# Token table by one-hot products, and one weight transfer per tile in two mixture-of-experts stages

**Trace summary.** One profiled execution on the slowest core, in us unless ns is written; L12 is line 12 of the kernel. 1 busy time (PEld: TensorE's weight loads), 2 busy tenths in 40 slices (PEclk: granted clock), 3 DMA queues, 4 the chain that ended last, 5 costly groups with the idle time before them and its releaser, 6 DMA issues. The chain is left out here.

```text
span 1338.3 us, 24694 instructions
## 1 busy us (share of the span) xinstructions
PE 970.7 (73%) x8739; PEld 875.3 (65%) x8739; DVE 373.1 (28%) x922; ACT 396.9 (30%) x1010; POOL 352.3 (26%) x532
## 2 busy tenths in 40 slices
PE   5782109999999838999980798389999985249930
PEld 4672108898898737888870687368888874239830
DVE  2223400111011124445322000236566544200015
ACT  1110004444443413556530233133443420002210
POOL 0310450000000033433114000335544432320025
PEclk9776559999999966999995799689999996569975
DMA  6796128888888800000001788000000000049852
GB/s 180 181 225 156 29 71 273 276 282 274 279 280 268 277 28 17 18 14 11 2 1 37 232 284 279 28 5 5 9 8 5 1 1 0 18 140 291 270 171 59
DMA packets 59812, 166.85 MB, mean 125 GB/s; under 512 B 11261, under 2 KB 33126, under 8 KB 53608
## 3 DMA queue, kind: packets, MB, share of 16 engines
q1 hardware_dynamic: 48872, 136.72, 31.9%
q0 software_dynamic: 10880, 29.32, 8.3%
HBM read 140.31 MB, written 25.68 MB: 124 GB/s over the span
## 5 line engine op out<-in xcount | busy, mean ns | idle before, releaser
L841 PE MATMUL ps<-hid,wB 128*128 128x128 f32 x1216 | 144.5, 277 | 6.5 <-ACT hid L887 6.0
L841 PEld LDWEIGHTS ps<-hid,wB 128*128 128x128 f32 x1216 | 138.7, 192 | 12.5 <-ACT hid L887 12.2
L725 PE MATMUL ps<-t_ident,xin 128*128 128x128 f32 x78 | 24.7, 316 | 120.2 <-DMA xin<-slots_in 120.2
L733 PE MATMUL ps<-xT,wA 128*128 128x128 f32 x744 | 100.3, 284 | 0.4 <-DMA wA<-e_a 0.3
L733 PEld LDWEIGHTS ps<-xT,wA 128*128 128x128 f32 x744 | 95.6, 200 | 1.0 <-issue 0.9
L725 PEld LDWEIGHTS ps<-t_ident,xin 128*128 128x128 f32 x78 | 11.1, 143 | 128.8 <-DMA xin<-slots_in 117.9
L935 POOL DMA_DIRECT2D slots_out<-yo x38 | 20.6, 542 | 257.9 <-DVE yo L918 252.7
L646 POOL DMA_INDIRECT slots_in<-H,slot_of x64 | 63.7, 996 | 93.2 <-DVEq L706 74.6
L1033 PE MATMUL ps<-wB,hid 128*128 128x192 f32 x408 | 75.5, 335 | 8.9 <-ACT hid L1055 7.6
L1805 POOL TENSOR_TENSOR big<-big 128x392 f32<-128x392 f32 x48 | 51.4, 1092 | 95.1 <-DVE big L1872 94.6
L1033 PEld LDWEIGHTS ps<-wB,hid 128*128 128x128 f32 x408 | 65.6, 190 | 13.6 <-issue 7.1
(11 more groups left out here) (253 smaller groups left out, 1952.0 us busy)
## 6 DMA issues: line engine op xcount, KB each, us to landing
wB<-e_b SPq DMA_DIRECT2D x40, 1028.0 KB, 6.8
wA<-e_a SPq DMA_DIRECT2D x40, 576.0 KB, 4.8
wA<-e_a SPq DMA_DIRECT2D x41, 384.0 KB, 6.5
wB<-e_b SPq DMA_DIRECT2D x18, 675.0 KB, 4.7
wB<-e_b SPq DMA_DIRECT2D x20, 576.0 KB, 4.9
wC<-e_c SPq DMA_DIRECT2D x39, 224.5 KB, 3.2
xin<-slots_in SPq DMA_DIRECT2D x84, 96.0 KB, 5.7
slots_out<-yo POOLq DMA_DIRECT2D x72, 96.0 KB, 3.8
```

The lines of the kernel that those rows point to most:

```text
L725: pe.transpose(ps[:, bank, 0:SLOT], x[:, 0:128], ident[:, :])
L733: pe.matmul(out_of(m), w[:, m * 128:(m + 1) * 128], x[:, 0, :], start=(m < 2), stop=False, skip_group_check=True)
L841: mm = pe.matmul(h2_at(m), w2[:, k, m * 128:(m + 1) * 128], hid[u][:, k, :], start=(k == 0 and m == 0), stop=(k == 3), skip_group_check=True)
```

**Starting point.**

| | before |
|---|---|
| time, median of 3 | 1335.69 us |
| the profiled execution's own time | 1340.09 us |
| span of its profile | 1338.3 us |
| TensorE matmul busy | 970.7 us (73%) |
| TensorE weight load busy | 875.3 us (65%) |
| VectorE, ScalarE, GpSimd busy | 373.1, 396.9, 352.3 us |
| mean granted TensorE clock | 0.85 of full speed |
| DMA moved | 166.85 MB, mean 125 GB/s |

**Reference program.**

```
h = patches(x) + position                       # 1568 x 192
for layer in 0, 1, 2, 3:
    h = norm(h + attention_layer(h))
    logits = h @ gate                           # layers 0, 1, 3
    p = softmax(logits)
    layer 0: 32 experts, 2 per token, 192-512-512-64-192, gelu
    layer 1:  9 experts, 1 per token, 192-768-192, gelu, biases (one of the 9 is a pass-through)
    layer 3:  8 experts, 1 per token, 192-768-192, relu
    h = norm(h + sum_k coef_k * expert_k(h))
```

**Patch.**

- `slots_in` is gone. The rows of H are stored in token order to `h_rows` by plain transfers, as they are made. A table `row_of` (which token stands at slot s of tile t) is made on the core: for each token a one-hot row over the 128 places in a tile, and a row over the tiles that holds the token's number at its tile; TensorE multiplies the two and sums over all tokens. The expert stage gathers its tiles from `h_rows` by this table with an indirect DMA on GpSimd's queue, and its output stores in `experts` go out on SyncE's queue.
- `route` becomes `routing`, part of the expert stage's own blocks, with scratch that isn't in the weight buffers. SyncE starts the weight loads once the table of experts is known.
- In `experts` the weights of both layers lie side by side in DRAM and in SBUF (`wAB`) and are loaded by one transfer with one semaphore, issued for tile t+2 behind the store of tile t.
- The last pair of tiles is taken out of the loop in all three expert stages, and tiles past the end are not loaded or computed.

```diff
-        slots_in = dram("slots_in", [(TMAX + 8) * SLOT, D])
+        h_rows = dram("h_rows", [NTOK, D])
+        rows_at = h_rows.rearrange("(t p) n -> p t n", p=TR)
+        rows_stored = nc.alloc_semaphore("rows_stored")
...
-        wA = [sb(f"wA{u}", [128, FF + FF // 2]) for u in range(2)]
-        wB = [sb(f"wB{u}", [128, 2056]) for u in range(2)]
+        W_FIRST = FF + FF // 2
+        wAB = [sb(f"wAB{u}", [128, W_FIRST + 2056]) for u in range(2)]
+        wA = [w[:, 0:W_FIRST] for w in wAB]
+        wB = [w[:, W_FIRST:] for w in wAB]
...
+                    def store_rows(i, l):
+                        hold(sp, S[l]["kept"], i + 2)
+                        tiles = ds((i * 2 + l) * CT, CT)
+                        sp.dma_start(rows_at[:, tiles, :], H[:, tiles, :]).then_inc(rows_stored, 16)
...
-                        for w in slots:
-                            for n in range(parts):
-                                pool.dma_start(w[ds(i * parts + n, 1)].rearrange("o p n -> (o p) n"),
-                                               common[0:64, 0:NT, :].rearrange("p t n -> p (t n)")).then_inc(cleared, 16)
+                        for n in range(parts):
+                            pool.dma_start(slots[ds(i * parts + n, 1)].rearrange("o p n -> (o p) n"),
+                                           common[0:64, 0:NT, :].rearrange("p t n -> p (t n)")).then_inc(cleared, 16)
...
-                    for k in range(K):
-                        pool.wait_ge(slots_known, k + 1)
-                        for t in range(NT):
-                            pool.indirect_dma_start(slots_in, bass.IndirectOffsetOnAxis(slot_of[:, k, t:t + 1], 0),
-                                                    H[:, t, :], None).then_inc(scattered, 16)
-                    pool.wait_ge(scattered, 16 * K * NT)
...
+                for k in range(K):
+                    for h in range(2):
+                        pe.wait_ge(slot_hot, piece(k, h) + 1)
+                        if (k, h) in by_vector:
+                            pe.wait_ge(last_hot, 1)
+                        else:
+                            pe.wait_ge(tile_hot, piece(k, h) + 1)
+                        for t in range(HT):
+                            mm = pe.matmul(ps[0:SLOT, LIST, 0:T1], slot_at(k, h)[:, t, :], tile_at(k, h)[:, t, :],
+                                           start=(k == 0 and h == 0 and t == 0), stop=(k == K - 1 and h == 1 and t == HT - 1))
+                mm.then_inc(listed_ps, 1)
...
+            def hot_tiles(eng, k, h, made):
+                for t in range(HT):
+                    o = h * HT + t
+                    ins = eng.tensor_scalar(tile_at(k, h)[:, t, :], tab["tile_start"][:, 0:T1], high[k][:, o:o + 1],
+                                            tab["token_no"][:, o:o + 1], ALU.is_equal, ALU.mult)
+                ins.then_inc(made, 1)
+
+            def place_pool(pool):
+                for k in range(K):
+                    hold(pool, picked, k + 1)
+                    for h in range(2):
+                        if (k, h) not in by_vector:
+                            hot_tiles(pool, k, h, tile_hot)
...
+                def pick(k):
+                    ch.link(dve.tensor_tensor(cand, hot[k], at_slot, ALU.mult))
+                    ch.link(dve.tensor_reduce(slot_f[k], cand, AX, ALU.add))
+                    ch.link(dve.tensor_copy(slot_of[:, k, 0:NT], slot_f[k]))
+                    ch.link(dve.tensor_scalar(low_i[k], slot_of[:, k, 0:NT], SLOT - 1, None, ALU.bitwise_and))
+                    ch.link(dve.tensor_copy(low[k], low_i[k]))
+                    dve.tensor_tensor(high[k], slot_f[k], low[k], ALU.subtract).then_inc(picked, 1)
+                    hold(dve, picked, k + 1)
+
+                def hot_slots(k, h):
+                    dve.tensor_tensor(slot_at(k, h), bc(tab["slot_no"][:, :].unsqueeze(1), [TR, HT, SLOT]),
+                                      bc(low[k][:, part(h)].unsqueeze(2), [TR, HT, SLOT]), ALU.is_equal).then_inc(slot_hot, 1)
+
+                pick(0)
+                hot_slots(0, 0)
+                hot_slots(0, 1)
+                if K == 2:
+                    pick(1)
+                    hot_slots(1, 0)
+                    hot_tiles(dve, 1, 1, last_hot)
+                    hot_slots(1, 1)
...
+                dve.wait_ge(listed_ps, 1)
+                dve.tensor_copy(row_of[:, 0:T1], ps[0:SLOT, LIST, 0:T1]).then_inc(listed, 1)
...
+        def gather_rows(r, x_in, x_ps, listed, copied):
+
+            def gather_tile(pool, u, index):
+                pool.indirect_dma_start(xin[u][:, :], None, h_rows, bass.IndirectOffsetOnAxis(index, 0)).then_inc(x_in[u], 16)
+
+            def first_rows(pool):
+                hold(pool, rows_stored, (r + 1) * NCH * 16)
+                hold(pool, listed, 1)
+                for t in range(4):
+                    if t >= 2:
+                        hold(pool, x_ps, t - 1)
+                    gather_tile(pool, t % 2, row_of[:, t:t + 1])
+
+            def next_rows(pool, t, u):
+
+                hold(pool, x_ps, t - 1)
+                pool.tensor_copy(row_next[u][:, :], row_of[:, ds(t, 1)]).then_inc(copied, 1)
+                hold(pool, copied, t - 3)
+                gather_tile(pool, u, row_next[u][:, 0:1])
+
+            return first_rows, next_rows
...
                 @block.sync
                 def _(sp):
-                    n = steps(sp)
+                    hold(sp, tables_made, 1)
+                    last = before_last(sp)
 
                     def piece(name, t):
                         e = sp.value_load(exp_of[0:1, ds(t, 1)], min_val=0, max_val=E - 1)
                         return d[name][ds(e, 1)].rearrange("o p n -> (o p) n")
 
-                    def load_x(t, u):
-                        sp.dma_start(xin[u][:, :], slots_in[ds(t * SLOT, SLOT), :]).then_inc(x_in[u], 16)
-
-                    def load_a(t, u):
-                        sp.dma_start(wA[u][:, :], piece(f"e{r}_a", t)).then_inc(wa_in[u], 16)
-
-                    def load_b(t, u):
-                        sp.dma_start(wB[u][:, 0:WB], piece(f"e{r}_b", t)).then_inc(wb_in[u], 16)
-
-                    load_x(0, 0)
-                    load_a(0, 0)
-                    load_x(1, 1)
-                    load_b(0, 0)
-                    load_a(1, 1)
-                    load_b(1, 1)
-                    hold(sp, x_ps, 1)
-                    load_x(2, 0)
-                    hold(sp, x_ps, 2)
-                    load_x(3, 1)
-                    hold(sp, h1_ps, 1)
-                    load_a(2, 0)
-                    with sp.Fori(0, n) as i:
+                    def load_w(t, u):
+                        sp.dma_start(wAB[u][:, 0:W_ALL], piece(f"e{r}_w", t)).then_inc(w_in[u], 16)
+
+                    def store_y(t, u):
+                        hold(sp, y_made, t + 3)
+                        sp.dma_start(slots_out[ds(t * SLOT, SLOT), :], yo[u][:, :]).then_inc(y_out[u], 16)
+
+                    for u in range(2):
+                        sp.sem_inc(y_out[u], 16)
+                    load_w(0, 0)
+                    load_w(1, 1)
+                    with sp.Fori(0, last) as i:
                         for u in range(2):
                             t = i * 2 + u
-                            hold(sp, x_ps, t + 3)
-                            load_x(t + 4, u)
-                            hold(sp, h1_ps, t + 2)
-                            load_a(t + 3, 1 - u)
-                            hold(sp, y_made, t + 3)
-                            load_b(t + 2, u)
-
-                    hold(sp, wb_in[0], n * 16 + 16)
-                    hold(sp, wb_in[1], n * 16 + 16)
-                    hold(sp, wa_in[0], n * 16 + 32)
-                    hold(sp, wa_in[1], n * 16 + 16)
-                    hold(sp, x_in[0], n * 16 + 32)
-                    hold(sp, x_in[1], n * 16 + 32)
+                            store_y(t, u)
+                            load_w(t + 2, u)
+                    for u in range(2):
+                        store_y(last * 2 + u, u)
+                    for u in range(2):
+                        hold(sp, y_out[u], last * 16 + 32)
...
                     def first_layer(t, u, nth, ahead=True):
                         pe.wait_ge(xT_made, t + 1)
-                        pe.wait_ge(wa_in[u], nth * 16)
+                        pe.wait_ge(w_in[u], nth * 16)
                         split_first(pe, wA[u], xT[u], FF, lambda m: h1_at(u, m)).then_inc(h1_ps, 1)
+
+                    def second_layer(t, u, nth):
+                        w2 = wB[u][:, 0:FM * D].rearrange("p (k n) -> p k n", k=FM)
+                        pe.wait_ge(h1_made, t + 1)
+                        pe.wait_ge(w_in[u], nth * 16)
+                        pe.wait_ge(y_made, t + 1)
+                        for k in range(FM):
+                            mm = pe.matmul(y_at(u), hid[u][:, k, :], w2[:, k, :], start=(k == 0), stop=(k == FM - 1))
+                        mm.then_inc(y_ps, 1)
 
```

(179 more changed lines are left out.)

214 lines of the change are left out of this document (88 added, 126 removed).

**Estimate beforehand.** Weight transfer and products in series were to bound the two later expert stages, at 14.3 us a round against 4.68. Adding 288 us, less 78 and 12, gave net +198 us: 1534 us, 8 times in 10 between 1478 and 1590.

**After the run.** Change in run time: +15.7%.

| | before | after |
|---|---|---|
| time, median | 1335.48 us (1331.12 to 1341.34, 4 runs) | 1544.76 us (1541.13 to 1550.48, 4 runs) |
| ratio to before | | 1.157, 95% interval 1.151 to 1.163 |
| span of the profile | 1338.3 us | 1548.8 us |
| TensorE matmul busy | 970.7 us | 1056.0 us |
| mean granted TensorE clock | 0.85 | 0.816 |

The account below looks back on a forecast made before the run.

Parts of the forecast that it names:

- would stand in series with the products: Two later expert stages: the merged weight transfer and the products no longer overlap; slower by over 1% given chance 0.95.
- Forecast 14.3 us: One round in the two later expert stages: transfer 6 us, y copy and issue 2 us, layers 6.3 us.
- transfer 6 us by forecast: Each round's single weight transfer of 1251 or 1152 KB, put at 6 us from earlier transfers of 1028 and 675 KB.
- y, store and load issue 2 us: In each round, the y copy, the store ahead of it and the expert number take 2 us.
- two layers at a fallen clock 6.3 us: Both expert layers in a round: some 4.3 us at the fast clock, put at 6.3 us after the wait.
- TensorE's clock fall in each wait: After 8 us without work the clock should be down: twelve matmuls took 2.77 us instead of 1.50 us.
- 288 us for the rounds: Two later expert stages: 14 + 16 = 30 rounds, each 9.6 us longer, add 288 us.
- one tile's 4.68 us: Two later expert stages before the change: one yo copy follows the other after 4.68 us.
- 90 us of gains: Gains set against the slower rounds; they win if a round costs under 7.7 us; faster by over 1%: chance 0.04.
- 78 of them from the token table: The token table removes the scatters before the expert stages, cutting TensorE's 120.2 us idle for xin to about 42.
- 12 were forecast with the halved zero fill: Leaving out the tiles loaded past the end, and the halved zero fill, give about 12 us.
- about 1 us per vector operation: Estimate for table building and gather, from vector operations of about 1 us each, leaving about 42 us of TensorE idling.

**Why the prediction was right, and where two of its terms were off.**

The forecast was 1534 us, slower by 198 us, in a range of 1478 to 1590; measured were 1544.76 us, slower by 209 us.

**The main cause.** The forecast was that one transfer for both layers' weights, issued only when y of the tile two before is made, would stand in series with the products, because TensorE's next large job needs it. That is the cause of the measured slowdown. With the weights in two transfers again, and everything else of the change kept, the kernel took 1299.02 us, 246 us less than the changed kernel; the kernel before, with the merged transfer alone put into it, took 1614.45 us instead of 1335. In the changed kernel TensorE waits 30 times for that transfer, 210.9 us in all.

**Order more than size.** In the changed kernel TensorE does the first layer of tile t+1, which waits for that tile's transfer, before the second layer of tile t. With the transfer untouched and only this order turned round, the time fell from 1544.76 to 1347.54 us: 197 of the 246 us. With half the bytes in each transfer it fell only to 1501.80 us. The Trainium skill, DMA: Bandwidth & Descriptors, in its Rules for kernel authors, asks for transfers of at least 1 MiB for bandwidth, and also to issue a transfer early and wait for it late. The trace agrees with both: with no other weight load under way 1152 KB landed in 5.3 us, and 576 KB in 3.7 us in the run with half the bytes, so the large one moved more per microsecond; but it could only be issued late, and a tile took 8.7 us longer in spite of the better rate.

**The length of a round.** By a round is meant the time from one tile's y to the next. Forecast 14.3 us, measured 13.7 by the y copies: transfer 6 us by forecast, 5.3 to 5.6 measured; y, store and load issue 2 us, measured 1.8; two layers at a fallen clock 6.3 us, measured 6.3 in layer 1 and 6.5 in layer 3.

**The clock.** The forecast had TensorE's clock fall in each wait and the first layer slow behind it. Measured: the first layer's first twelve matmul entries take 2.90 us behind the wait and 1.50 us behind other work, and the granted clock of the two stages is 0.75, against 0.96 before. With 26 products that nobody reads put behind each tile, so that they fill most of the wait, it was 1.00, and the kernel took 1483.34 us, 61 us less; 53 of them are shorter layers. The Trainium skill, TensorE: Matmul & The Clock Gate, HAM oscillation — how this bites in real kernels, describes the same pattern: a kernel that waits for a DMA in each of its tiles falls back to the slow clock each time, and pays for it again in each tile. The trace agrees with it, with 1.6 us per tile in layer 1 and 1.9 in layer 3.

**First term that was mis-sized: 288 us for the rounds.** Measured: 30 x 8.7 = 261 us, 27 less. About 18 of the 27 come from the round itself, 13.7 us and not 14.3, most of it the transfer put at 6 us. The other 9 or 10 come from the pace before the change, for which the forecast took one tile's 4.68 us: the average over the stages was 5.21 and 4.82 us. In layer 1 the activation then also waited for the second piece of the weights, 45.8 us in 14 waits.

**Second term that was mis-sized: 90 us of gains, 78 of them from the token table.** What the profile shows is 50 us in all (261 - 210.5). The three routing stretches became shorter by 19.4, 8.2 and 8.5 us, 36 us together where 78 were forecast. That the weights are loaded when the first tile comes, which the forecast did not count, gave another 5.3 us in each of the two later stages, and their tails without the tiles past the end 18 us together, where 12 were forecast with the halved zero fill. The step that failed is "about 1 us per vector operation", from which the forecast left 42 of the 120 us that TensorE waited; about 84 stay. It took the making of the table for a chain of such operations. In the deep expert stage, layer 0's, the table takes 24 one-hot operations on GpSimd, 18 us, and four groups of products of 3.6 us each on TensorE, 25.7 us from the first one-hot row to the finished table; the gather's first tile reaches TensorE another 4 us later. Stretches that the forecast held for untouched took 14 us more: SyncE stores rows of H before it sends for the late constants, whose first load goes out at 86.3 us instead of 76.3, and the first choice of experts starts 4.1 us later; the deep stage takes 5.3 us more although fewer loads are made, and the stretch with retention 6.0 us more. None of the three was isolated by a run.

The two errors have opposite signs: 27 us too much slowdown from the rounds, and 40 us too much gain set against it. That the sum came out within 11 us is therefore in part luck; the mechanism of the slowdown was right.

**What to carry to other kernels.**

A buffer's load can start only when the last reader of any part of it is done, and must have landed for the first reader of any part; so before merging two loads, write down for each buffer when it comes free and which instruction needs it next, in the program order of the engine that reads it. Where first and last readers of neighbouring tiles interleave, merging takes the overlap away, unless the reader's order is changed with it. And a wait of several microseconds on TensorE costs more than its length, as the work behind it starts at the lower clock: here 1.6 to 1.9 us on top of 7.

**What the runs showed of the hardware that was not expected.**

- The same one-hot operation of 98x60 elements in float32 took 0.24 us on VectorE and 0.54 us on GpSimd while VectorE was idle (8 in 4.34 us). The 16 before them on GpSimd took 13.74 us, and the mean of 0.86 us misleads: 13 of them took 0.56 to 0.67 us, also beside several short operations of VectorE, and three took 3.18, 1.73 and 1.76 us. Each of these three began within 0.1 us of a comparison of 98x1024 elements on VectorE (two in a row in the first case, with a product of 98x512 behind them) and ended 0.3 to 0.5 us after that work did. In layer 1 the same shows: the first of 16 GpSimd operations takes 2.56 us beside two such comparisons, the others 0.45. It looks as if GpSimd stood still for VectorE's large two-input operations, which would be some 5 of the 18 us; no run tested it.
- One product of 128x128 by 128x128 in float32 shows as two matmul entries, about 0.115 us apart at full clock: 50 products are x100 and take 11.33 us. Whoever counts one entry for each product gets half of the time.
